# Three spectrum biases move from the turned rows to bf16 products on TensorE

### What does this kernel compute?

```python
def unit_projection(x):
    f = jnp.fft.fft(x)
    f = f / (jnp.abs(f) + EPS)
    return jnp.fft.ifft(f).real

def _L0_attn_ref(x, Wq, bq, Wk, bk, Wv, bv):
    query = unit_projection(jnp.einsum('bsd,ed->bse', x, Wq) + bq)
    keys = unit_projection(jnp.einsum('bsd,ed->bse', x, Wk) + bk)
    values = unit_projection(jnp.einsum('bsd,ed->bse', x, Wv) + bv)
    x_k = bind(keys, values)
    s = jnp.cumsum(x_k, axis=1)
    out = unbind(s, query)
    return out

x = x + _L0_attn_ref(_layernorm(x), ...)
x = x + _L0_xattn_ref(_layernorm(x), ctx, ...)   # 16 heads, softmax
x = x + _L0_ffn_ref(_layernorm(x), ...)
```

### What does the change do?

The added 1 and the shift of `wf` go. The bias spectra are computed at set-up as before, but are kept as three more rows of `bias_rows` (split in three bf16 parts), and each spectrum piece begins with one bf16 product of 512 columns, `add_bias`, which writes the bias into the PSUM bank before the 12 products add to it. It stands ahead of the wait for `hT_lo`. On ScalarE the copy of `hT` becomes a plain copy; on VectorE the low part becomes a plain subtraction, as for the other turned rows. The helpers `add_bias`, `rows_times` and `rest_of` exist already.

```diff
@@ -39,8 +39,8 @@
 K_RUNS = [(0, HI, 1), (1, HI, 2)]
 STACK_DMAS = 2 * len(Q_RUNS)
 
-NB = 2
-B_V, B_O = range(NB)
+NB = 5
+BK_F, BV_F, BQ_F, B_V, B_O = range(NB)
 PARTS_AT = (0, 32, 64)
 
 PAIRS = H // 2
@@ -138,7 +138,6 @@
         bias_rows = sb("bias_rows", [P, NB, D], BF16)
         picks_sb = sb("picks_sb", [P, P], BF16)
         vec = sb("vec", [P, 4, D])
-        one = sb("one", [P, 1])
         cols = sb("cols", [P, 6, DC])
         unit_eps = sb("unit_eps", [P, 1])
         eps_sb = sb("eps_sb", [P, ST])
@@ -170,9 +169,6 @@
             rest = tb("rest", [P, NB, D])
             mid = tb("mid", [P, NB, D], BF16)
             wf_raw = tb("wf_raw", [P, 3, DC, D])
-            row_sums = tb("row_sums", [P, 3, DC])
-            ab_left = tb("ab_left", [P, 3, DC])
-            shift = tb("shift", [P, 3, D])
             wq_raw = tb("wq_raw", [P, DC, D])
             wv_raw = tb("wv_raw", [P, DC, D])
             idft_raw = tb("idft_raw", [P, DC, D])
@@ -215,10 +211,9 @@
                     pool.memset(half_neg[:], -0.5).then_inc(setup_g, 1)
                     pool.memset(minus_one[:], -1.0).then_inc(setup_g, 1)
                     pool.memset(unit_eps[:], EPS_UNIT).then_inc(setup_g, 1)
-                    pool.memset(one[:], 1.0).then_inc(setup_g, 1)
+                    pool.wait_ge(setup_g, 4)
+                    pool.memset(bias_rows[96:P], 0.0).then_inc(setup_g, 1)
                     pool.wait_ge(setup_g, 5)
-                    pool.memset(bias_rows[96:P], 0.0).then_inc(setup_g, 1)
-                    pool.wait_ge(setup_g, 6)
 
                 @block.tensor
                 def _(pe):
@@ -231,7 +226,7 @@
                                                  dft_sb[:, e, :], start=(e == 0), stop=(e == DC - 1))
                         last.then_inc(setup_mm, 1)
 
-                    pe.wait_ge(setup_v, 8)
+                    pe.wait_ge(setup_v, 6)
                     for i in range(3):
                         for e in range(DC):
                             last = pe.matmul(psum[3 + i][:, 0:D], abw[:, i, e, :], dft_sb[:, e, :],
@@ -252,19 +247,12 @@
                         v.wait_ge(setup_v, n_v[0])
 
                     v.wait_ge(first_in, 16 * N_FIRST_LOADS)
-                    chain(v.tensor_reduce(row_sums[:], aw[:], AX.X, ALU.add))
-                    chain(v.tensor_tensor(ab_left[:], ab[:], row_sums[:], ALU.subtract))
                     for i in range(3):
                         for c in range(DC):
-                            chain(v.tensor_scalar(abw[:, i, c, :], tri_sb[:, 1, :], ab_left[:, i, c:c + 1], None,
-                                                  ALU.mult))
+                            chain(v.tensor_scalar(abw[:, i, c, :], tri_sb[:, 1, :], ab[:, i, c:c + 1], None, ALU.mult))
                     for i in range(3):
-                        v.wait_ge(setup_mm, 4 + i)
-                        chain(v.tensor_copy(shift[:, i], psum[3 + i][:, 0:D]))
-                    for i in range(3):
-                        chain(v.scalar_tensor_tensor(wf_raw[:, i], shift[:, i].unsqueeze(1).to_broadcast([P, DC, D]),
-                                                     1.0 / D, psum[i][:, :].rearrange("p (c n) -> p c n", c=DC),
-                                                     ALU.mult, ALU.add))
+                        v.wait_ge(setup_mm, i + 1)
+                        chain(v.tensor_copy(wf_raw[:, i], psum[i][:, :].rearrange("p (c n) -> p c n", c=DC)))
                     chain(v.tensor_copy(wf[:, 0], wf_raw[:]))
                     chain(v.tensor_tensor(wf[:, 1], wf_raw[:], wf[:, 0], ALU.subtract))
                     v.wait_ge(w_in, 16 * (N_LOADS - N_FIRST_LOADS))
@@ -272,6 +260,9 @@
                     for parts, raw in ((wq_sb, wq_raw), (wv_sb, wv_raw), (idft_sb, idft_raw)):
                         chain(v.tensor_copy(parts[:, 0], raw[:]))
                         chain(v.tensor_tensor(parts[:, 1], raw[:], parts[:, 0], ALU.subtract))
+                    for i in range(3):
+                        v.wait_ge(setup_mm, 4 + i)
+                        chain(v.tensor_copy(full[:, BK_F + i], psum[3 + i][:, 0:D]))
                     chain(v.tensor_copy(hi[:], full[:]))
                     chain(v.tensor_tensor(rest[:], full[:], hi[:], ALU.subtract))
                     chain(v.tensor_copy(mid[:], rest[:]))
@@ -290,7 +281,6 @@
         w.idft = idft_sb
         w.tri = tri_sb
         w.ident = id_sb
-        w.one = one[:]
         w.ident_bf = idb_sb
         w.bias = bias_rows
         w.picks = picks_sb
@@ -310,7 +300,7 @@
         feed_forward(nc, w, psum, x1_dram, o_dram, wr_t, wk_t, wv_t, out)
 
 
-SETUP_V = 2 + 6 + 3 + 3 + 2 + 1 + 6 + 6
+SETUP_V = 6 + 3 + 2 + 1 + 6 + 3 + 6
 
 
 
@@ -605,8 +595,9 @@
                     turn(bank, g_sb, name)
                 elif name in ("spec_k", "spec_v", "spec_q"):
                     i = ("spec_k", "spec_v", "spec_q").index(name)
+                    add_bias(bank, BK_F + i)
                     pe.wait_ge(hT_lo, st.after(0))
-                    rows_times(bank, hT, w.wf[:, :, i], name, start=True)
+                    rows_times(bank, hT, w.wf[:, :, i], name)
                 elif name == "turn_m":
                     pe.wait_ge(m_lo, st.after(3))
                     to = bank[:].bitcast(BF16)
@@ -791,7 +782,7 @@
                         if st.past(-1):
                             act.wait_ge(pe_done["spec_q"], st.after(-1, 1))
                         act.wait_ge(pe_done[name], st.after(-1))
-                        act.activation(flat(hT[:, 0]), bank, ACT.Identity, bias=w.one).then_inc(hT_hi, 1)
+                        act.activation(flat(hT[:, 0]), bank, ACT.Copy).then_inc(hT_hi, 1)
                     elif name == "turn_q":
 
                         r = st.slot(2)
@@ -1002,8 +993,7 @@
                         if st.past(-1):
                             v.wait_ge(pe_done["spec_q"], st.after(-1, 1))
                         v.wait_ge(hT_hi, st.after(-1))
-                        v.scalar_tensor_tensor(hT[:, LO], work["turn_h"][:].rearrange("p (c n) -> p c n", c=DC), 1.0,
-                                               hT[:, HI], ALU.add, ALU.subtract).then_inc(hT_lo, 1)
+                        rest_of(hT, work["turn_h"]).then_inc(hT_lo, 1)
                     if slot == 14 and st.live(0):
                         if st.past(0):
                             v.wait_ge(pe_done["turn_g"], st.after(0, 1))
```

### Where does the old version spend its time?

The page is one execution under the profiler, slowest core; times in us unless marked ns, Lnnn a source line. Parts: engine busy times, 40 slices in busy tenths (PEclk is TensorE's granted clock), DMA queues, the critical chain, the costliest instruction groups (busy, mean ns, idle before and its releaser), DMA issues. The chain is left out here.

```text
span 1254.8 us, 28530 instructions
## 1 busy us (share of the span) xinstructions
PE 1159.8 (92%) x9365; PEld 919.5 (73%) x9370; DVE 1038.1 (83%) x2335; ACT 868.0 (69%) x1410; POOL 504.8 (40%) x910
## 2 busy tenths in 40 slices
PE   7878999999999999999999999998776899999997
PEld 5466777777777777777777777775433788888886
DVE  5279999999999999999999999996411889899985
ACT  0265788887888877888778888886442577667664
POOL 0534334443344333443334433342111555665652
PEclk9999999999999999999999999999757899999999
DMA  3137676656765567655776557764402132233231
GB/s 108 34 89 166 142 157 135 164 124 155 154 146 145 127 155 150 144 145 129 154 150 146 143 137 155 150 143 110 89 20 93 60 101 84 91 100 98 78 93 43
DMA packets 135740, 150.72 MB, mean 120 GB/s; under 512 B 10112, under 2 KB 115072, under 8 KB 135680
## 3 DMA queue, kind: packets, MB, share of 16 engines
q1 hardware_dynamic: 135680, 149.96, 49.6%
HBM read 89.63 MB, written 60.29 MB: 119 GB/s over the span
## 5 line engine op out<-in xcount | busy, mean ns | idle before, releaser
L909 DVE TENSOR_REDUCE neg_max<-n_pair 128x4 f32<-128x1024 f32 x256 | 311.8, 1218 | 61.6 <-PE n_pair L668 57.3
L745 ACT ACTIVATE probs<-t_pair 128x1024 f32<-128x1024 f32 x256 | 263.0, 1028 | 39.5 <-PE t_pair L686 39.3
L571 PE MATMUL bank<-wf,hT 128*128 128x256 f32 x1152 | 159.4, 288 | 3.6 <-DVE hT L1005 3.4
L571 PEld LDWEIGHTS bank<-wf,hT 128*128 128x128 f32 x1152 | 140.6, 188 | 23.4 <-issue 11.1
L708 PE MATMUL bank<-probs,v_sb 128*32 128x256 f32 x2048 | 144.7, 402 | 0.0
L668 PE MATMUL n_pair<-k_stack,q_stack 48*128 48x256 f32 x1024 | 130.3, 333 | 11.4 <-DVE neg_max L909 11.3
L668 PEld LDWEIGHTS n_pair<-k_stack,q_stack 48*128 48x128 f32 x1024 | 77.5, 187 | 59.2 <-issue 37.2
L686 PE MATMUL t_pair<-q_stack,k_stack 51*128 51x256 f32 x1024 | 108.4, 290 | 12.5 <-ACT probs L745 7.4
L1094 POOL TENSOR_TENSOR o_sb<-q_rows,heads 128x256 f32<-128x256 f32 x64 | 47.2, 738 | 169.2 <-DVE heads L923 169.2
L814 ACT ACTIVATE spec<-bank 128x512 f32<-128x512 f32 x96 | 58.0, 604 | 60.3 <-PE bank L571 60.3
L1027 POOL TENSOR_TENSOR var_eps<-moments,eps_sb 128x2 f32<-128x2 f32 x64 | 12.6, 197 | 209.2 <-DVE moments L878 209.1
(11 more groups left out here) (164 smaller groups left out, 2799.2 us busy)
## 6 DMA issues: line engine op xcount, KB each, us to landing
k_scratch<-k_parts SPq DMA_DIRECT2D x32, 512.0 KB, 2.8
q_scratch<-q_parts SPq DMA_DIRECT2D x32, 512.0 KB, 3.3
k_stack<-k_scratch SPq DMA_DIRECT2D x64, 256.0 KB, 5.2
q_stack<-q_scratch SPq DMA_DIRECT2D x64, 256.0 KB, 6.6
x_sb<-in_x SPq DMA_DIRECT2D x32, 256.0 KB, 3.0
cT<-in_ctx SPq DMA_DIRECT2D x32, 256.0 KB, 3.0
k_stack<-k_scratch SPq DMA_DIRECT2D x64, 128.0 KB, 4.1
q_stack<-q_scratch SPq DMA_DIRECT2D x64, 128.0 KB, 7.2
```

The costliest lines, as they stand in the source:

```text
L571: last = pe.matmul(bank[:, s * D:(s + 1) * D], left[:, part, c, s * P:(s + 1) * P], right[:, other, c], start=(start and s + c + part + ot ...
L745: act.activation(probs[:, 2 * (j % 4):2 * (j % 4) + 2].rearrange("p h s n -> p (h s n)"), t_pair[:], ACT.Exp, scale=SOFTMAX_SCALE).then_in ...
L909: v.tensor_reduce(neg_max[:, st.slot(off), :, 2 * j:2 * j + 2].rearrange("p s c -> p c s"), n_pair[:].rearrange("p (c s n) -> p c s n", c= ...
```

### How fast was the old version?

| | |
|---|---|
| median of 3 runs | 1264.74 us (1258.69 to 1266.51) |
| profiled execution, its own time | 1256.58 us |
| span of the profile | 1254.8 us |
| TensorE products busy | 1159.8 us (92%) |
| TensorE weight loads busy | 919.5 us (73%) |
| VectorE busy | 1038.1 us (83%) |
| ScalarE busy | 868.0 us (69%) |
| GpSimd busy | 504.8 us (40%) |
| granted TensorE clock, mean | 0.971 |

### What was predicted before the run?

It took attention to be bound by TensorE's program order, with VectorE close behind. 1264.7 us plus 11.5 for the products minus 3 taken up gave about 1273 us, with 1262 to 1287 in 8 of 10 cases.

### Did it help?

The edit cost 1.2% of the run time.

| | before | after |
|---|---|---|
| median | 1261.72 us of 4 runs (1258.51 to 1266.51) | 1275.49 us of 4 runs (1273.75 to 1278.11) |
| profiled execution, its own time | 1256.58 us | 1273.75 us |
| span of the profile | 1254.8 us | 1272.0 us |
| mean granted clock | 0.971 | 0.98 |

The kernel became slower: the ratio is 1.0116 with a 95% interval of 1.0091 to 1.0142, some 13.8 us by the medians. A fourth run of the kernel before stands among these, so its median is 3 us lower than the one the prediction started from.

What follows compares the result with a forecast made beforehand.

Steps and rivals of the forecast that it cites:

- The price of a product by starts: Attention, TensorE: each added bias product was to cost some 0.12 us, 11.5 us for all 96.
- something hides behind the product: TensorE: the next product's weight load probably hides behind the bias product, so it adds far less than its own 0.39 us.
- waits take up 3 us: Attention: TensorE's waits at the cumulative sum (20.8 us) and for the maxima (8.4 us) were to absorb 3 us.
- The query piece: Query spectrum: its bias product comes just where VectorE begins to run without gaps, a reason for taking off 3 us.
- the prediction's way to end not slower: Attention: VectorE sets most of a step's pace; the products sink wholly into cumulative-sum waits, leaving 1264 us; no separate chance.
- Set-up even: Set-up: VectorE loses a reduction and a dependence but splits five bias rows instead of two; no net change.
- the plain copy and subtraction off the path: Attention: ScalarE's plain copy and VectorE's subtraction of hT were claimed off the path, with no term in the sum.

### Why was the prediction right, and which step of it failed?

The forecast of a small loss, 1273 us, was right in direction and near in size: 1275.49 us measured, in the range of 1262 to 1287. **The main cause of the slowdown is that the three bias products stand in TensorE's program order, ahead of the work that the next cumulative sum waits for, so that each lengthens a step of attention by its price.** With these products alone left out, the kernel took 1263.6 us against 1275.49 with them and 1262.09 for the kernel before; a step, measured from one product at the cumulative sum to the next, fell from 26.38 to 26.00 us. With each product issued twice it took 1295.96 us.

That the forecast time came so near is in part luck. Its start, 1264.7 us, was the median of three runs; with a fourth it is 1261.72. The loss that it forecast was 8.5 us, and 13.8 us were measured: it took 3 us off that were not saved, and did not have the place of the tiles. So it held a change within 1% the likeliest, at 0.58, where the measured loss is 1.16%.

- **The price of a product by starts, 0.12 us and not its own 0.39 us: right.** The 12 products that make the keys' spectrum took 1.52 us without their bias product and 1.65 us with it, 0.13 us more, and the step grew by 0.38 us for three. Over 32 batches that is 12.2 us, where the prediction had 11.5. The prediction's 0.12 us came from two different pieces, the value projection with its bias product and the inverse without; pieces of 12 products differ among themselves (1.49 to 1.54 us), so some of its precision was luck.
- **That something hides behind the product: borne out in number.** A second copy of each product cost 0.21 us, so the first saves 0.08 us that the second does not. That the saved part is the next product's weight load is a reading and was not tried by itself.
- **That waits take up 3 us: this step failed.** The prediction took 3 us off because TensorE waits at the cumulative sum and for the maxima. The wait at the cumulative sum was 20.8 us in the middle of attention both before and after. The reason is the chain: what ends this wait is made from all three spectra and moves back with them. From the first product behind the query's piece to the next cumulative sum it was 12.02 or 12.03 us with no bias product, with one and with two. The query piece, where VectorE was to run without gaps, cost the step as much as the others, 0.13 us. With GpSimd's scaling of the query spectrum held back in both kernels until VectorE's normalising of `h_sb` was done, the two waits were 20.8 and 4.7 us before against 20.7 and 5.5 us after, and the gap was still 13.8 us. This also answers the prediction's way to end not slower, in which the products sink into these waits.
- **Set-up even, and the plain copy and subtraction off the path: right, as far as their sum shows.** All of these are in the kernel without the products, which was only 1.5 us slower than before, and its step of 26.00 us is that of the kernel before with its tiles moved to the same place, 25.99 us. The copy of the turned rows on ScalarE did become cheaper, 592 ns against 682, and the time did not follow.
- **What the prediction did not have: the place of tiles in SBUF.** The larger bias tile moves the tiles behind it by 1504 bytes in each partition, and pieces of 12 products that the change does not touch took 0.03 to 0.04 us longer. Moving the attention tiles of the kernel before by the same 1504 bytes lengthened its step from 25.85 to 25.99 us and brought its last cumulative sum 4.0 us later; its time grew by 6.0 us, or by 2 if each kernel is held against its own runs of before, and that difference of times is not clear of noise. This is the smaller part of the loss. Putting the tiles back in the kernel after gave back 0.10 us of a step (median) and 3.2 us up to the last cumulative sum, but only 0.6 us of the time, because the stages behind took 3.2 us longer in that profile. There some pieces stayed long in half of the steps with the tiles at their old place, so what makes a piece long is not settled.
- **The strongest rival from the traces, a meeting of VectorE's normalising of `h_sb` with GpSimd's scaling of the query spectrum, fell.** In the profiled pair the normalising was long in 7 of 26 steps before and 21 of 26 after, and a long step costs 0.5 us. But with the meeting removed the kernel before took 1248.84 us and the kernel after 1262.66: the gap is 13.8 us, as without it. The profiled execution of the kernel before, 1256.58 us against a median of 1261.72, mostly escaped it. That its other executions did not, and that the two profiles lie 17.2 us apart and the medians 13.8 for this reason, is likely but not shown, since only one execution of each kernel has its steps on record.

The 12.2 us of the products and 4.0 us of the place sum to 16.2 us; in the pair without the meeting the last cumulative sum came 15.3 us later (856.87 against 841.53 us), and the medians differ by 13.8. The runs of one kernel spread by 4 us and more, and the rest was not pursued.

### What carries over to other kernels?

Price an instruction added to a full in-order engine by the distance between starts around a twin that the kernel already has, not by its own length; and take nothing off for waits whose end depends on the very work that is delayed: measure, from the delayed work to the end of the wait, whether the distance is fixed. Before comparing two profiles, look whether steps come in more than one length: a single profile can be a lucky one. Here the removal of the meeting that made them unequal, one added wait on GpSimd, was worth 13 us, as much as the change cost. A change that resizes a tile moves all tiles behind it, and that can cost by itself. Where a difference of a few microseconds is in question, compare the stage that was changed: what followed the last cumulative sum here took 403.6 to 409.0 us, as the profile was of one kernel or another, and hid part of what the tiles' place did.

### What did the runs show of the hardware?

- A VectorE `tensor_scalar` of 128x256 float32 from SBUF took 0.40 us alone. Where it started together with GpSimd's 128x508 multiplication, one of the two was drawn out: it took up to 1.42 us beside a multiplication of 1.17 us, or 0.40 us beside one of 1.34 us.
- A bf16 product of 512 columns at the head of a piece of 12 products cost 0.13 us; a second one in front of it cost 0.21 us. The granted clock in this stretch was 1.00, the 2.4 GHz level.
- The 12 products of the inverse took 1.49 us by starts with the tiles of the stage at one place, and 1.52 to 1.53 us with them 1504 bytes further. The 12 of the query projection took 1.54 or 1.59 us from step to step of one kernel, with the tiles at one place.
